# A decoder layer on one core: input loads on two queues, and four small roots moved from GpSimd to ScalarE and VectorE

## The chip, the core and the metric

The kernel runs on one core of a Trainium2 chip. The time is that of one execution on the device in microseconds (us), as the median of several runs. Engines are named as in the profile: PE (TensorE matmul), PEld (TensorE weight load), DVE (VectorE), ACT (ScalarE), POOL (GpSimd), SP (SyncE, which only issues transfers here). "ACTq" and "SPq" are the instruction queues of ACT and SP as far as they issue transfers.

## The reference, cut to what matters

x is 8 batches of 128 tokens with 128 channels, fp32. Three layers follow one another; each is applied to a layer norm of x and added to x:

```python
x = x + attn(_layernorm(x), ...)     # layer norm again inside, projections q k v beta, a scan over 128 tokens, out projection
x = x + xattn(_layernorm(x), ctx)    # relative-position attention over 120 context tokens, 16 heads
x = x + ffn(_layernorm(x), ...)      # router over 8 experts, top 2, and a shared expert
def _layernorm(x, eps=1e-5): return (x - mean) / sqrt(var + eps)
```

The change touches the first norm pair (before the scan) and the norm that opens the cross attention (after the scan).

## The kernel before, in words

Everything is written out by hand: one instruction stream for each engine, each in its own order, tied by semaphores. Tokens lie on the 128 partitions, xs is [128, 8 batches, 128 channels]. The batches go in two groups of GB = 4; g or h is the group.

**Start.** SP issues x in two transfers of 256 KB (L429), then wqkvb, ctxT, Wk and more weights on the same queue (L431 to L442). ACT issues cols (the bias and scale columns, L700) and ident (the identity matrix, L701) on its own queue, loads its Sqrt table (L728), waits for both, and makes four diagonal matrices of the biases (L732). PE waits for them and multiplies them by ones (L1448), which gives the bias rows; then it transposes the normed input z batch by batch (L1452), and projects k, beta, v and q (L1463). PE works its stream in order, so the transposes stand behind L1448. ACT copies the bias rows (L735) and evicts each group of transposes with scale and shift to nT (L739), which the projections need as their weights.

DVE makes, for each group, the statistics (L976, L981) and two values for each batch, v(1+eps)+eps^2 and v+eps, into lnv (L1011, L1013). POOL raises the 8 values of a group to the power -0.5 (L520), and DVE makes z with the result (L1019).

**Scan.** From about 20 us to 102 us DVE steps through the 128 tokens, four instructions each (L1090 to L1107), with POOL, PE and ACT beside it.

**Behind the scan.** PE makes the out projection in four banks (L1525). For each group DVE adds it to xs (L1168), and takes statistics (L976, and for group 0 also L981 and L985, var = v+eps). POOL raises var to -0.5 into rs (inverse_roots, L527), and DVE writes the normed batches to qn (normalise, L992). In the kernel before, the sum and the statistics of group 1 stand ahead of group 0's normalise on DVE. PE transposes qn (queries, L1534), ACT evicts it to qT (L837), PE projects the first head pair (hq_project(0), L1544) and only then transposes group 1. ACT switches its table to Exp at L907, ahead of L837. The heads' loop follows: positions (L1565), scores (L1585), exponentials (L876), values (L1617).

Of the kernel before, what the change touches and what calls it, by code (L numbers as in the profile page):

```python
# [5 lines left out]
B, T, C = 8, 128, 128  # L6
# [15 lines left out]
GB = 4  # L22
NG = B // GB
# [10 lines left out]
SCALE = float(C) ** -0.5  # L34
# [3 lines left out]
def layer(nc, x, ctxT, mask, w_qkvb, w_out, cols, rows, consts, Wq, Wk, WvT, WrT, Wo, head_w, rot_tab,  # L38
# [4 lines left out]
    ALU = mybir.AluOpType  # L43
    ACT = mybir.ActivationFunctionType
# [4 lines left out]
    with ctx:  # L49
# [3 lines left out]
        def sem(name):  # L53
            return ctx.enter_context(nc.semaphore(name))
# [4 lines left out]
        xs = sb("xs", [128, B, C])  # L59
        qn = sb("qn", [128, B, C])  # L60
# [10 lines left out]
        cols_s = sb("cols_s", [128, 8])  # L71
        maskadd = sb("maskadd", [128, B, J], bf16)
        mask_s = sb("mask_s", [128, B, J], u8)
        small = sb("small", [128, 16])
# [3 lines left out]
        rs = sb("rs", [128, B])  # L78
        var = sb("var", [128, B])
        neg_half = sb("neg_half", [128, B])  # L80
        lnv = sb("lnv", [128, 2, 2, GB])
        lnr = sb("lnr", [128, 2, 2, GB])
        base_scale = sb("base_scale", [128, B])
        base_shift = sb("base_shift", [128, B])
        ones = sb("ones", [128, 128])
# [104 lines left out]
               "Wr", "Wo", "tail", "mask", "up", "down", "pw", "share0", "share1", "share2"]}  # L190
        var_ready = sem("var_ready")
        rs_ready = sem("rs_ready")
        lnv_ready = sem("lnv_ready")
        lnr_ready = sem("lnr_ready")
        coef_ready = sem("coef_ready")
# [50 lines left out]
        qn_ready = sem("qn_ready")  # L246
# [179 lines left out]
        @block.sync  # L426
        def _(sp):
            for h in range(2):
                sp.dma_start(xs[:, h * GB:(h + 1) * GB, :],  # L429
                             x[h * GB:(h + 1) * GB, :, :].rearrange("b t c -> t b c")).then_inc(ld[f"x{h}"], 16)  # L430
            sp.dma_start(wqkvb_s, w_qkvb).then_inc(ld["wqkvb"], 16)  # L431
            sp.dma_start(ctxT_s, ctxT).then_inc(ld["ctx"], 16)
            sp.dma_start(Wk_s, Wk).then_inc(ld["Wk"], 16)
# [80 lines left out]
        def _(pool):  # L514
            nc.gpsimd.memset(neg_half[:, :], -0.5).then_inc(pool_own, 1)
            nc.gpsimd.memset(ones[:, :], 1.0).then_inc(ones_ready, 1)
            pool.wait_ge(pool_own, 1)
            for h in range(2):
                pool.wait_ge(lnv_ready, 2 * h + 2)
                nc.gpsimd.tensor_tensor(lnr[:, h, :, :].rearrange("p a b -> p (a b)"),  # L520
                                        lnv[:, h, :, :].rearrange("p a b -> p (a b)"),
                                        neg_half[:, :], ALU.pow).then_inc(lnr_ready, 1)

            def inverse_roots(i, g):

                pool.wait_ge(var_ready, i + 1)
                nc.gpsimd.tensor_tensor(rs[:, g * GB:(g + 1) * GB], var[:, g * GB:(g + 1) * GB],  # L527
                                        neg_half[:, 0:GB], ALU.pow).then_inc(rs_ready, 1)

# [102 lines left out]
                                            ALU.add).then_inc(base_ready, 1)  # L632
            products(NC - 2)
            products(NC - 1)
            for i in range(2):
                inverse_roots(i, i)
            pool.wait_ge(qn_ready, B)
            nc.gpsimd.tensor_tensor(xs[:, :, :], xs[:, :, :],
                                    rows_s[:, 2:3, :].to_broadcast([128, B, C]), ALU.add).then_inc(bias_added, 1)
# [57 lines left out]

        @block.scalar
        def _(act):
            act.dma_start(cols_s[:, :], cols).then_inc(ld["cols"], 16)  # L700
            act.dma_start(ident[:, :], consts[:, 0:128]).then_inc(ld["ident"], 16)  # L701

# [23 lines left out]

            act.wait_ge(ones_ready, 1)
            nc.scalar.activation(small[:, 4:5], ones[:, 0:1], ACT.Sqrt)  # L728
            act.wait_ge(ld["cols"], 16)
            act.wait_ge(ld["ident"], 16)  # L730
            for m in range(4):
                nc.scalar.activation(diag[:, m, :], ident[:, :], ACT.Identity,  # L732
                                     scale=cols_s[:, 2 + m:3 + m]).then_inc(diag_ready, 1)
            act.wait_ge(bias_ps, 1)
            nc.scalar.activation(bias_rows, ps[:, 7, :].rearrange("p (m c) -> p m c", m=4),  # L735
                                 ACT.Copy).then_inc(bias_ready, 1)
# [76 lines left out]
            def outputs_out(m):  # L813

                t0, t1 = BLOCKS[m]
                act.wait_ge(att_ps, m + 1)
                nc.scalar.activation(o_s[:, :, t0:t1],
                                     ps[:, OUT_BANKS[m % 2], 0:(t1 - t0) * DH]
                                     .rearrange("p (t i) -> p i t", i=DH), ACT.Copy).then_inc(att_ev, 1)

            for m in range(NC):
                if m + 2 < NC:
                    fill_values(m + 2)
                ctx_part_out(m)
                if m == 3:
                    act.wait_ge(coef_ready, 4)
                    for b in range(B):
                        nc.scalar.activation(xs[:, b, :], xs[:, b, :], ACT.Identity, scale=base_scale[:, b:b + 1],
                                             bias=base_shift[:, b:b + 1]).then_inc(scaled_ready, 1)
                if m:  # L830
                    outputs_out(m - 1)
            outputs_out(NC - 1)

            def queries_out(g):

                act.wait_ge(qnT_ps, g + 1)
                nc.scalar.activation(qT[:, g * GT:(g + 1) * GT], ps[:, MISC if g else FULL_BANKS[0], :],  # L837
                                     ACT.Copy).then_inc(qT_ready, 1)
# [65 lines left out]
                nc.scalar.activation(rt[:, 2, :, :], rt[:, 1, :, :], ACT.Exp).then_inc(route_exp, 1)  # L904

            act.wait_ge(small_ready, 1)
            nc.scalar.activation(small[:, 5:6], small[:, 1:2], ACT.Exp)  # L907
            queries_out(0)
            queries_out(1)
            for s in range(NP):  # L910
                if s and not SCORES < s <= VALUES:
# [50 lines left out]
        def _(dve):  # L962
# [3 lines left out]
            def own(ins):  # L966
                ins.then_inc(vec, 1)
                count[0] += 1

            def settle():  # L970

                dve.wait_ge(vec, count[0])

            def stats(src, b0, b1):
                for b in range(b0, b1):
                    own(nc.vector.bn_stats(st[:, b, :], src[:, b, :]))  # L976

            def aggregate(b0, b1):
                settle()
                for b in range(b0, b1):  # L980
                    own(nc.vector.bn_aggr(mv[:, b, :], st[:, b, :]))  # L981

            def variance(b0, b1):
                settle()
                nc.vector.tensor_scalar(var[:, b0:b1], mv[:, b0:b1, 1], LN_EPS, None, ALU.add).then_inc(var_ready, 1)  # L985
                norms[0] += 1

            def normalise(dst, src, b0, b1, n, ready=None):

                dve.wait_ge(rs_ready, n)  # L990
                for b in range(b0, b1):
                    ins = nc.vector.tensor_scalar(dst[:, b, :], src[:, b, :], mv[:, b, 0:1], rs[:, b:b + 1],  # L992
                                                  ALU.subtract, ALU.mult)
                    if ready is None:
                        own(ins)
                    else:
                        ins.then_inc(ready, 1)
# [1 line left out]

            nc.vector.memset(hist[:, 0:3, :, :], 0.0).then_inc(zero_ready, 1)  # L1000
            nc.vector.memset(hist[:, 3:RING, :, COLS - 1], 0.0).then_inc(zero_ready, 1)
            dve.wait_ge(ld["cols"], 16)
            nc.vector.tensor_scalar(small[:, 0:1], cols_s[:, 5:6], 0.5, None, ALU.mult)
            own(nc.vector.tensor_scalar(small[:, 1:2], cols_s[:, 6:7], SCALE, None, ALU.mult))
            for h in range(2):
                dve.wait_ge(ld[f"x{h}"], 16)
                stats(xs, h * GB, (h + 1) * GB)
                aggregate(h * GB, (h + 1) * GB)
                settle()
                v = mv[:, h * GB:(h + 1) * GB, 1]  # L1010
                nc.vector.tensor_scalar(lnv[:, h, 0, :], v, 1.0 + LN_EPS, LN_EPS * LN_EPS, ALU.mult,  # L1011
                                        ALU.add).then_inc(lnv_ready, 1)
                nc.vector.tensor_scalar(lnv[:, h, 1, :], v, LN_EPS, None, ALU.add).then_inc(lnv_ready, 1)  # L1013
            nc.vector.tensor_scalar(small[:, 3:4], cols_s[:, 7:8], SCALE, None, ALU.mult).then_inc(small_ready, 1)
            for h in range(2):
                dve.wait_ge(lnr_ready, h + 1)
                for bl in range(GB):
                    b = h * GB + bl
                    nc.vector.tensor_scalar(z[:, b, :], xs[:, b, :], mv[:, b, 0:1], lnr[:, h, 0, bl:bl + 1],  # L1019
                                            ALU.subtract, ALU.mult).then_inc(z_ready, 1)  # L1020
# [143 lines left out]
            for g in range(NG):  # L1164
                b0, b1 = g * GB, (g + 1) * GB
                dve.wait_ge(x2_ps, 2 * g + 2)
                two = xs[:, b0:b1, :].rearrange("p (a b) c -> p a (b c)", a=2)
                own(nc.vector.tensor_tensor(two, two, x2_rows(g), ALU.add))  # L1168
                settle()
                stats(xs, b0, b1)  # L1170
                if g == 0:
                    aggregate(b0, b1)
                    variance(b0, b1)
            normalise(qn, xs, 0, GB, 1, qn_ready)
            aggregate(GB, B)
            variance(GB, B)
            normalise(qn, xs, GB, B, 2, qn_ready)

            def with_positions(k):

# [648 lines left out]
```

## Time and profile before

| what | value |
|---|---|
| median of 3 runs | 309.72 us (309.7 to 310.79) |
| the profiled execution | 309.53 us, span of its instructions 307.7 us |
| PE busy | 274.7 us (89%) |
| DVE busy | 212.9 us (69%) |
| POOL busy | 190.4 us (62%) |
| ACT busy | 175.2 us (57%) |

The span is what the trace covers, from the first instruction to the last; the time of an execution has 1.8 us more around it. Times in the rows below are counted from the start of the span.

### The profile page before, as it was taken

The page shows a single profiled execution, that of the slowest core. Times are in us where ns is not written, and L with a number is a line of the kernel's source. Part 1 is how long each engine was busy: PE and PEld are TensorE (multiplying, and loading weights), DVE is VectorE, ACT ScalarE, POOL GpSimd, SP SyncE. Part 2 cuts the span into 40 slices and gives each one's busy share as a digit, 9 for nine tenths or more (in the row PEclk, how much of TensorE's full clock was granted, in tenths as well). Part 3 has the DMA queues.
Part 4 walks back from the last instruction along what each step waited for, and adds up shares of the span by engine and source line. Part 5 has one row for each costly group of instructions (what it writes and reads, how often), then busy time and mean ns, then how long its engine had stood idle before and what let it go on. Part 6 is the DMA issues. An engine that isn't in the chain of part 4 may idle for free.

```text
span 307.7 us, 7265 instructions
## 1 busy us (share of the span) xinstructions
PE 274.7 (89%) x2548; PEld 188.6 (61%) x2548; DVE 212.9 (69%) x866; ACT 175.2 (57%) x515; POOL 190.4 (62%) x208
## 2 busy tenths in 40 slices
PE   1975967899999938889999999998899999999997
PEld 0874424864555814466777777787766349944496
DVE  5689999999999474587556666788676467333411
ACT  3279543478455303479998989887873553233300
POOL 3149897996995023279878877899840399038500
PEclk9998699999999978999999999999999999999999
DMA  7820000000020082887456574566110940094001
GB/s 231 285 71 0 1 1 0 4 0 0 1 68 3 0 220 101 261 272 234 148 150 196 162 217 156 148 200 151 49 37 26 246 107 0 32 261 123 0 2 34
DMA packets 29157, 32.33 MB, mean 105 GB/s; under 512 B 5632, under 2 KB 21312, under 8 KB 29120
## 3 DMA queue, kind: packets, MB, share of 16 engines
q1 hardware_dynamic: 28832, 31.80, 35.2%
q8 instruction: 20, 0.33, 0.5%
q14 instruction: 17, 0.14, 0.2%
q10 hardware_dynamic: 288, 0.07, 0.1%
HBM read 21.40 MB, written 10.45 MB: 104 GB/s over the span
## 4 chain that ended last, share of the span: by engine, by line
PE 59%; DVE 28%; ACT 4%; issue 4%; POOL 4%; DMA 1%; DVEq 0%; POOLq 0%
PE ps L1668 8%; PE ps L1617 7%; PE ps L1651 6%; PE ps L1653 6%; PE ps L1565 5%; DVE ps L1098 5%; PE ps L1544 5%; PE ps L1439 5%; DVE ps L1101 5%; DVE ps L1090 4%; PE ps L1585 4%; PE ps L1605 4%; DVE region L1107 4%; PE ps L1501 2%; PE ps L1463 1%
## 5 line engine op out<-in xcount | busy, mean ns | idle before, releaser
L876 ACT ACTIVATE region<-region,nmax 128x120 f32<-128x120 f32 x128 | 48.9, 384 | 5.6 <-DVE nmax L1193 5.3
L645 POOL TENSOR_TENSOR region<-region,maskadd 128x480 f32<-128x480 f32 x32 | 41.9, 1332 | 12.1 <-DMA region<-rel_rows 12.1
L681 POOL TENSOR_TENSOR region<-region,hvo 128x512 f32<-128x512 f32 x22 | 27.4, 1277 | 15.4 <-DMA hvo<-pw_rows 12.9
L1314 DVE TENSOR_TENSOR region<-hk,ps 128x512 f32<-128x512 f32 x28 | 19.2, 684 | 24.1 <-ACT hk L888 24.1
L1617 PE MATMUL ps<-hvo,region 120*128 120x128 f32 x256 | 33.6, 281 | 1.0 <-DVE region L1216 0.9
L660 POOL TENSOR_TENSOR region<-region,rden 128x480 f32<-128x480 f32 x32 | 32.0, 1001 | 2.5
L888 ACT ACTIVATE hk<-ps 128x512 f32<-128x512 f32 x28 | 16.7, 595 | 29.4 <-PE ps L1653 29.4
L1098 DVE TENSOR_REDUCE ps<-ps 128x8 f32<-128x96 f32 x128 | 33.0, 258 | 0.0
L1617 PEld LDWEIGHTS ps<-hvo,region 120*128 120x128 f32 x256 | 30.7, 191 | 3.2 <-DVE region L1216 1.8
L1101 DVE TENSOR_TENSOR ps<-region,ps 128x80 f32<-128x80 f32 x128 | 30.7, 240 | 0.4 <-POOL region L565 0.3
L857 ACT ACTIVATE region<-ps 128x302 f32<-128x302 f32 x64 | 23.0, 413 | 13.4 <-PE ps L1565 13.4
L1090 DVE TENSOR_TENSOR ps<-region,ps 128x80 f32<-128x80 f32 x128 | 30.2, 236 | 0.0
L1186 DVE TENSOR_TENSOR region<-ps,region 128x480 f32<-128x480 f32 x32 | 20.8, 650 | 13.5 <-PE ps L1585 12.2
L1439 PE MATMUL ps<-region 128*120 128x512 f32 x64 | 28.9, 597 | 1.1 <-ACT hvo L721 1.1
L1651 PE MATMUL ps<-qT,region 128*128 128x512 f32 x56 | 28.8, 596 | 0.0
L1653 PE MATMUL ps<-qT,region 128*128 128x512 f32 x56 | 28.6, 592 | 0.0
L1107 DVE TENSOR_TENSOR region<-region,ps 128x64 f32<-128x64 f32 x129 | 27.5, 214 | 0.7 <-POOL region L586 0.6
L1565 PE MATMUL ps<-hr,region 64*32 64x151 f32 x1024 | 23.8, 295 | 2.4 <-DVE region L1201 1.2
L1668 PEld LDWEIGHTS ps<-hk,region 128*128 128x128 f32 x224 | 25.4, 192 | 0.5 <-issue 0.5
L1668 PE MATMUL ps<-hk,region 128*128 128x128 f32 x224 | 25.6, 276 | 0.0
L1216 DVE COPY region<-ps 120x512 f32<-120x512 f32 x26 | 17.9, 688 | 10.4 <-PE ps L1605 10.4
L876 ACT ACTIVATION_READ_ACCUMULATOR region<-region,nmax 128x1 f32 x128 | 24.1, 188 | 0.0
(164 smaller groups left out, 538.4 us busy)
## 6 DMA issues: line engine op xcount, KB each, us to landing
rel_rows<-region SPq DMA_DIRECT2D x32, 302.0 KB, 3.0
region<-rel_rows SPq DMA_DIRECT2D x64, 120.0 KB, 2.9
hvo<-pw_rows SPq DMA_DIRECT2D x8, 256.0 KB, 4.9
region<-in_W SPq DMA_DIRECT2D x2, 512.0 KB, 4.2
hvo<-pw_rows SPq DMA_DIRECT2D x4, 224.0 KB, 4.5
hvo<-pw_rows SPq DMA_DIRECT2D x4, 192.0 KB, 4.5
hvo<-pw_rows SPq DMA_DIRECT2D x4, 160.0 KB, 4.4
xs<-in_x SPq DMA_DIRECT2D x2, 256.0 KB, 3.6
```

What stands on the lines that cost most here:

```text
L645: nc.gpsimd.tensor_tensor(rel[:, m % 3, half, :, :].rearrange("p k (j b) -> p k j b", b=2), rel[:, m % 3, half, :, :].rearrange("p k (j b) ...
L876: ins = nc.scalar.activation(pbuf[:, k % 4, b, :], pbuf[:, k % 4, b, :], ACT.Exp, bias=nmax[:, c:c + 1], accum_out=rsum[:, c:c + 1])
L1090: return nc.vector.tensor_tensor(terms[:, :, :, c0:c0 + 5], hist[:, row(t - 3), :, :].rearrange("p i (a f) -> p i a f", a=2), kxp[:, 9 * t ...
L1098: return nc.vector.tensor_reduce(err[:, t % 2, :], terms[:, :, :, c0:c0 + 6], AXY, ALU.add)
L1101: return nc.vector.tensor_tensor(terms[:, :, t % 2, 5:5 + COLS], kb[:, (t // CH) % 2, t % CH, :, :], err[:, t % 2, :].unsqueeze(2).to_broa ...
L1107: return nc.vector.tensor_tensor(hist[:, row(t), :, 0:DH], hist[:, row(t - 1), :, 0:DH], terms[:, :, t % 2, 6:6 + DH], ALU.subtract)
L1439: nc.tensor.matmul(ps[0:J, bank, :], ctxT_s[:, a, :], VO[:, h, :], start=True, stop=True).then_inc(ctxp_ps, 1)
L1565: ins = nc.tensor.matmul(ps[q * IQ:(q + 1) * IQ, full_banks(u)[k], 0:2 * REACH] .rearrange("p (r b) -> p r b", b=2)[:, :, b], hqv[r:r + 64 ...
L1617: ins = nc.tensor.matmul(ps[:, Y_BANK, bl * C:(bl + 1) * C], pT[:, k % 4, bl, :], hvo[:, g * GB + bl, q, place * C:(place + 1) * C], start ...
L1651: nc.tensor.matmul(ps[:, bank, :], W1_s[:, i, :], qT[:, g * GT:(g + 1) * GT], start=True, stop=True)
L1653: nc.tensor.matmul(ps[:, bank + 1, :], W2_s[:, i, :], qT[:, g * GT:(g + 1) * GT], start=True, stop=True).then_inc(up_ps, 1)
L1668: ins = nc.tensor.matmul(ps[:, bank, col:col + C], hid(i)[:, tok], W3_s[:, i, :], start=(i == 0), stop=(i == UNITS - 1))
```

## The change

The input comes in four transfers of 128 KB: batches 0, 1 and 4, 5 on SP's queue, batches 2, 3 and 6, 7 on ACT's queue, where they stand ahead of cols and ident. In the first norm pair ACT takes a Sqrt of lnv in place, behind the four diagonal matrices of L732, and DVE takes the reciprocal into lnr; POOL does nothing there. In the norm behind the scan it is the same with var and rs; group 0's reciprocal and normalise stand ahead of group 1's statistics on DVE; group 0's root stands ahead of its eviction (L837) on ACT and group 1's root behind it, then the Exp of L907, then group 1's eviction. A Sqrt of one column is added ahead of the last outputs_out. DVE's wait for cols moves behind the statistics of both groups, and one unused scaling of cols (L1003) goes. The later norms keep POOL's power.

```diff
@@ -190,6 +190,7 @@
+        root_ready = sem("root_ready")
@@ -426,8 +427,8 @@  SP
             for h in range(2):
-                sp.dma_start(xs[:, h * GB:(h + 1) * GB, :],
-                             x[h * GB:(h + 1) * GB, :, :].rearrange("b t c -> t b c")).then_inc(ld[f"x{h}"], 16)
+                sp.dma_start(xs[:, h * GB:h * GB + 2, :],
+                             x[h * GB:h * GB + 2, :, :].rearrange("b t c -> t b c")).then_inc(ld[f"x{h}"], 16)
@@ -514,16 +515,11 @@  POOL
             nc.gpsimd.memset(ones[:, :], 1.0).then_inc(ones_ready, 1)
-            pool.wait_ge(pool_own, 1)
-            for h in range(2):
-                pool.wait_ge(lnv_ready, 2 * h + 2)
-                nc.gpsimd.tensor_tensor(lnr[:, h, :, :].rearrange("p a b -> p (a b)"),
-                                        lnv[:, h, :, :].rearrange("p a b -> p (a b)"),
-                                        neg_half[:, :], ALU.pow).then_inc(lnr_ready, 1)
 
             def inverse_roots(i, g):
 
                 pool.wait_ge(var_ready, i + 1)
+                pool.wait_ge(pool_own, 1)
@@ -632,8 +628,6 @@
             products(NC - 1)
-            for i in range(2):
-                inverse_roots(i, i)
@@ -697,6 +691,9 @@  ACT
+            for h in range(2):
+                act.dma_start(xs[:, h * GB + 2:(h + 1) * GB, :],
+                              x[h * GB + 2:(h + 1) * GB, :, :].rearrange("b t c -> t b c")).then_inc(ld[f"x{h}"], 16)
             act.dma_start(cols_s[:, :], cols).then_inc(ld["cols"], 16)
             act.dma_start(ident[:, :], consts[:, 0:128]).then_inc(ld["ident"], 16)
@@ -726,11 +723,25 @@
             nc.scalar.activation(small[:, 4:5], ones[:, 0:1], ACT.Sqrt)
+
+            def first_roots(h):
+
+                act.wait_ge(lnv_ready, 2 * h + 2)
+                nc.scalar.activation(lnv[:, h, :, :], lnv[:, h, :, :], ACT.Sqrt).then_inc(root_ready, 1)
+
+            def second_roots(g):
+
+                act.wait_ge(var_ready, g + 1)
+                nc.scalar.activation(var[:, g * GB:(g + 1) * GB], var[:, g * GB:(g + 1) * GB],
+                                     ACT.Sqrt).then_inc(root_ready, 1)
+
             act.wait_ge(ld["cols"], 16)
             act.wait_ge(ld["ident"], 16)
             for m in range(4):
                 nc.scalar.activation(diag[:, m, :], ident[:, :], ACT.Identity,
                                      scale=cols_s[:, 2 + m:3 + m]).then_inc(diag_ready, 1)
+            for h in range(2):
+                first_roots(h)
             act.wait_ge(bias_ps, 1)
@@ -829,6 +840,7 @@
                 if m:
                     outputs_out(m - 1)
+            nc.scalar.activation(small[:, 4:5], ones[:, 0:1], ACT.Sqrt)
             outputs_out(NC - 1)
@@ -904,8 +916,10 @@
             act.wait_ge(small_ready, 1)
+            second_roots(0)
+            queries_out(0)
+            second_roots(1)
             nc.scalar.activation(small[:, 5:6], small[:, 1:2], ACT.Exp)
-            queries_out(0)
             queries_out(1)
@@ -985,6 +999,11 @@  DVE
+            def reciprocals(dst, src, n, ready):
+
+                dve.wait_ge(root_ready, n)
+                nc.vector.reciprocal(dst, src).then_inc(ready, 1)
+
@@ -999,11 +1018,8 @@
-            dve.wait_ge(ld["cols"], 16)
-            nc.vector.tensor_scalar(small[:, 0:1], cols_s[:, 5:6], 0.5, None, ALU.mult)
-            own(nc.vector.tensor_scalar(small[:, 1:2], cols_s[:, 6:7], SCALE, None, ALU.mult))
             for h in range(2):
-                dve.wait_ge(ld[f"x{h}"], 16)
+                dve.wait_ge(ld[f"x{h}"], 32)
                 stats(xs, h * GB, (h + 1) * GB)
@@ -1011,8 +1027,11 @@
                 nc.vector.tensor_scalar(lnv[:, h, 1, :], v, LN_EPS, None, ALU.add).then_inc(lnv_ready, 1)
+            dve.wait_ge(ld["cols"], 16)
+            own(nc.vector.tensor_scalar(small[:, 1:2], cols_s[:, 6:7], SCALE, None, ALU.mult))
             nc.vector.tensor_scalar(small[:, 3:4], cols_s[:, 7:8], SCALE, None, ALU.mult).then_inc(small_ready, 1)
             for h in range(2):
+                reciprocals(lnr[:, h, :, :], lnv[:, h, :, :], h + 1, lnr_ready)
                 dve.wait_ge(lnr_ready, h + 1)
@@ -1166,15 +1185,20 @@
                 own(nc.vector.tensor_tensor(two, two, x2_rows(g), ALU.add))
-                settle()
-                stats(xs, b0, b1)
                 if g == 0:
+                    settle()
+                    stats(xs, b0, b1)
                     aggregate(b0, b1)
                     variance(b0, b1)
-            normalise(qn, xs, 0, GB, 1, qn_ready)
-            aggregate(GB, B)
-            variance(GB, B)
-            normalise(qn, xs, GB, B, 2, qn_ready)
+            for g in range(NG):
+                b0, b1 = g * GB, (g + 1) * GB
+                if g:
+                    settle()
+                    stats(xs, b0, b1)
+                    aggregate(b0, b1)
+                    variance(b0, b1)
+                reciprocals(rs[:, b0:b1], var[:, b0:b1], 3 + g, rs_ready)
+                normalise(qn, xs, b0, b1, g + 1, qn_ready)
```

## Rows read from the trace of the kernel before

**Rows 1.** The page: the chain that ended last, share of the span by engine

```profile
PE 59%; DVE 28%; ACT 4%; issue 4%; POOL 4%; DMA 1%; DVEq 0%; POOLq 0%
```

**Rows 2.** The chain of waits, first 9 us: start us, us, what

```profile
0.72 3.30 DMA xs<-in_x
...
5.75 3.25 POOL lnr L520 x2
```

**Rows 3.** Timeline of transfer issues: start us, us, engine line op, what

```profile
0.72 0.45 ACTq L700 DMA_DIRECT2D cols_s<-in_cols  x1
1.19 0.54 ACTq L701 DMA_DIRECT2D ident<-in_consts  x1
...
2.29 0.43 SPq L432 DMA_DIRECT2D region<-in_ctxT  x1
2.77 0.43 SPq L433 DMA_DIRECT2D region<-in_Wk  x1
```

**Rows 4.** Transfers: KB each, median us from issue to landing

```profile
region<-in_Wk SPq DMA_DIRECT2D x1, 512.0 KB, 6.1
...
region<-in_ctxT SPq DMA_DIRECT2D x1, 480.0 KB, 5.3
...
ident<-in_consts ACTq DMA_DIRECT2D x1, 64.0 KB, 3.7
```

**Rows 5.** DMA queues (q1 SP's, q10 ACT's): packets, MB, share; whole run, then 3.5 to 3.8 us

```profile
q10 hardware_dynamic: 288, 0.07, 0.1%
...
q1 hardware_dynamic: 133, 0.07, 74.4%
q10 hardware_dynamic: 70, 0.03, 38.6%
```

**Rows 6.** Timeline, 5 to 11 us: start us, us, engine line op, xcount [idle before <-releaser]

```profile
5.01 1.28 ACT L732 ACTIVATE hvo<-ident,cols_s 128x128 f32<-128x128 f32 x4 [1.76 <-DMA ident<-in_consts]
...
6.43 2.04 PE L1448 MATMUL ps<-hvo,ones 128*128 128x512 f32 x2 [6.43 <-ACT hvo L732]
...
8.27 2.40 PE L1452 MATMUL ps<-ident,hvo 128*128 128x128 f32 x8
...
9.03 1.12 DVE L1019 TENSOR_SCALAR hvo<-xs,mv,lnr 128x128 f32<-128x128 f32 x4 [0.49 <-POOL lnr L520]
9.37 0.78 ACT L739 ACTIVATE hvo<-ps,cols_s 128x512 f32<-128x512 f32 x1 [0.26 <-PE ps L1452]
...
10.46 4.41 PE L1463 MATMUL ps<-region,hvo 128*128 128x128 f32 x32
```

**Rows 7.** Timeline, 108 to 118 us

```profile
108.34 0.69 DVE L1168 TENSOR_TENSOR xs<-xs,ps 128x512 f32<-128x512 f32 x1 [4.43 <-PE ps L1525]
...
110.39 0.17 DVE L985 TENSOR_SCALAR var<-mv 128x4 f32<-128x4 f32 x1
110.46 0.68 DVE L1168 TENSOR_TENSOR xs<-xs,ps 128x512 f32<-128x512 f32 x1
...
111.97 1.10 DVE L992 TENSOR_SCALAR qn<-xs,mv,rs 128x128 f32<-128x128 f32 x4
112.35 1.24 PE L1534 MATMUL ps<-ident,qn 128*128 128x128 f32 x4 [4.14 <-DVE qn L992]
...
113.63 0.60 ACT L837 ACTIVATE qT<-ps 128x512 f32<-128x512 f32 x1 [7.69 <-PE ps L1534]
...
114.38 2.04 PE L1544 MATMUL ps<-qT,Wq_s 128*128 128x512 f32 x2 [0.78 <-ACT qT L837]
...
116.21 1.06 PE L1534 MATMUL ps<-ident,qn 128*128 128x128 f32 x4
```

**Rows 8.** Small pieces of work: line engine op, count: ns min/median/max

```profile
L907 ACT ACT_TABLE_LOAD  x1: 1283/1283/1283, 104.4 to 104.4; - x1
...
L1210 DVE RECIPROCAL rden<-rsum x2: 164/166/169, 135.5 to 137.1; 128x4 f32<-128x4 f32 x2
```

**Rows 9.** Windows: busy us of PE, PEld, DVE, ACT, POOL, then granted clock, DMA share, GB/s

```profile
112.00:113.00 1.00, 0.65 (x3) 0.50 (x3) 1.00 (x6) 0.00 (x0) 0.00 (x0) 0.50 0.98 273
```

## The prediction

> **What bounds the kernel now.** I read the page first: its chain that ended last [rows 1] is PE for 59% and DVE for 28%, with POOL at 4% and DMA at 1%. So the change works on small shares, and what matters is where in the chain they sit. The scan in the middle is DVE's own and is not touched; it starts when the projections are done, so what moves the projections moves everything behind them by as much. Only two short stretches are left to cost: the start, up to the first projection, and the norm behind the scan.
>
> In the start the chain of waits [rows 2] goes x (3.30 us), statistics, POOL's two powers (3.25), z, transposes, projections. A change that speeds up x and removes POOL's powers looks worth two us by that. But a second chain runs beside it with almost no slack, and the timeline shows it [rows 6]: ident lands, L732 starts at 5.01, L1448 at 6.43, and the transposes, which stand behind L1448 on PE, at 8.27. Group 0's transposes follow L1448 without a gap: they waited for PE. Group 1's waited for z, which was written from 9.03 to 10.15, and the first projection starts at 10.46. I call the start of L1448 T (6.43); the first projection is at T + 4.03.
>
> **The start, with T given.** L1448 holds PE for 8.27 - 6.43 = 1.84 us. Group 0's four transposes end about 9.33, at T + 2.90, just ahead of L739 at 9.37 [rows 6]. L739 takes 0.78, which gives T + 3.72. From an eviction's end to the matmul that has it as weights pass 114.38 - 114.23 = 0.15 [rows 7]. So the first projection can't start before T + 3.87. Is z ready for that now? ACT takes the roots right behind L732, 0.14 ahead of T; a root of 8 columns takes at most the 0.32 us of one of L732's four, the reciprocal 0.17 [rows 8], a group of z 1.12. Both groups: -0.14 + 0.32 + 0.17 + 1.12 + 0.17 + 1.12 = T + 2.76. Group 1's last transpose has its turn on PE only at about T + 3.3. So POOL's 3.25 us leave the chain, but what they uncover is T: the gain is 4.03 - 3.87 = 0.16 us. DVE's later wait for cols and the scaling that goes (one tiny instruction) hide in the wait for the roots. Nothing on POOL gets earlier work from this: its next instruction waits for the scaled keys.
>
> **Where T goes.** T is the landing of ident plus 1.51: 1.19 + 3.7 = 4.9 [rows 3, 4], then L732 and L1448. Two transfers are put in front of cols and ident on ACT's queue. Issues there are 0.47 us apart (0.72, 1.19 [rows 3]), so ident is issued at about 2.2, not 1.19. That is at least 1.0 us, if issue to landing stays at 3.7.
>
> It should not stay. Before, ident had only 4 KB of cols ahead of it on its queue, and shared the DMA engines with x, whose packets are 512 B like its own. q10 moved 288 packets in the whole run [rows 5], which is cols and ident alone: 128 rows each and 16 more for the semaphore. In 3.5 to 3.8 us q1 moved 133 packets and q10 70: a queue gets its share by packets, one of its own for one or two of the other. Now ACT's queue has 256 rows of x twice, 128 of cols and 128 of ident, 768 packets, and ident is the last. While they go by, one for one, SP's queue passes 768 of its own: 512 of x (the other half), the 128 of wqkvb and the 128 of ctxT, which are 2 KB and 3.75 KB each, because both carry one row for each partition. So ident lands no sooner than ctxT did: 2.29 + 5.3 = 7.6 us. The bytes that have gone by then are the same as before. With two of SP's packets for one of ACT's, or with a late start of ACT's queue, it is the landing of Wk: 2.77 + 6.1 = 8.9 [rows 3, 4]. I take the middle, 8.2: the landing comes 3.3 us later (2.7 to 4.0). Nothing hides it: L732, L1448 and both transposes queue behind it, and the roots too, as they stand behind L732 on ACT. x itself is not hurt enough to matter: its second half shares with wqkvb's packets only at the end.
>
> The start therefore costs 3.3 - 0.16 = **+3.1 us** (2.5 to 3.8).
>
> The page "DMA: Bandwidth & Descriptors" of the Trainium skill, in "Queues, rings and completion order", says that an engine goes round the queues that have work and drains a whole packet, typically 9 to 17 descriptors, before it switches. If ident's 8 rows on one engine went in one such turn, it would take four turns of ACT's queue against three or four of SP's, and the landing would lie between wqkvb's and ctxT's; that is the second rival below.
>
> **The norm behind the scan.** Before, group 0's var is written at 110.56, the sum of group 1 ends at 111.14, and group 1's statistics hold DVE until group 0's normalise starts at 111.97 [rows 7]. Now ACT's root is done by 110.56 + 0.32 = 110.9, under the sum. The reciprocal runs 111.1 to 111.27 and normalise starts at 111.29: 0.68 earlier. PE's transposes (112.35), the eviction (113.63) and L1544 (114.38) follow by the same 0.68, and so do the transposes of group 1 (116.21, now 115.53), which come behind L1544 on PE. Does group 1's z hold that? DVE is free at 112.39. Statistics, aggregate and variance of group 0 took from 109.03 to 110.56, so group 1's var is there at 113.9. Root 0.32, reciprocal 0.17, normalise 1.10 give 115.5, and the last transpose needs it at about 116.1. The Exp table load, until now hidden behind the last output, comes at 114.2 and takes 1.28 [rows 8]: done at 115.5, ahead of group 1's eviction at 116.6. The added Sqrt meets the table that ACT has loaded for the norms of the scan, and ACT idles there: nothing. The heads' loop starts 0.68 us earlier, and its chain is PE's [rows 1], so **-0.7 us**. If the loop waited for something else (the positions' transfers), it would be 0; if half of PE's slow clock stayed behind (it is at 0.50 there [rows 9], which is 1.2 GHz, after PE had idled), some tenths would be lost.
>
> **The sum.** +3.1 - 0.7 = +2.4 us on the profiled execution's 309.53, so 311.9; on the median of 309.72 it is 312.1. I say 312.0. The landing alone decides: the change breaks even when ident lands 0.86 us later than now, at 5.8.
>
> **Rivals.** (1) The queues share by bytes or ident keeps its 3.7 us: then it lands between 5.5 and 5.9, 0.6 to 1.0 later, and the sum is -0.3 to +0.1: 309.2 to 309.9, not slower. For it: in the trace ident, issued beside x, took little longer (3.7 us) than x (3.30). Against it: the counts of packets in 3.5 to 3.8 us, and that equal packets can't tell the two rules apart there. 20%. (2) The queues take turns by whole transfers: ident lands at 6.2 to 7.6, the sum is +0.4 to +1.8: 310.8 in the middle. For it only that rows show nothing against turns. 15%. (3) The gain behind the scan does not come (the Exp load or group 1's root in the way, or transfers that bind the loop), with ident late as forecast: +3.1, 312.8. 10%. (4) Ident is not late at all, because x in halves drains sooner: -0.9, 308.8, still not faster than 0.5%. 3%. The forecast itself: 52%, 311.4 to 312.9.
>
> 0.5% is 1.5 us, about what a measurement of this kernel can tell from no change. Slower by more: the forecast and (3), and the top of (2), 0.64. Faster by more needs 308.2, below every case: 0.03. The rest, 0.33. The range leaves out the low end of (1) and (4): 309.6 to 313.1.
>
> **What would show it.** In the changed profile: L732 starts at 8.3 (7.7 to 9.0), not 5.0; L1448 9.7; the first projection 3.9 us behind it; the scan's first step later by 3; DVE idle from about 7 us until then, ahead of the reciprocal, with ACT's root as what ends it. Behind the scan: normalise starts about 1 us after the sum's start of group 1 (0.83, was 1.51), the transposes as much earlier, and the table load of L907's successor lies between the two evictions with idle time behind it. The forecast is wrong if L732 starts before 6.5.

## The result, and where the time went

The changed kernel takes 313.63 us as the median of five runs (312.22 to 314.59), against 309.72: the ratio is 1.0115, with a 95% interval of 1.0095 to 1.0134. It is slower by 2.9 to 4.2 us. The forecast had the side and the main mechanism right and the size too small: 312.0, with 313.1 as the upper end.

The profiled execution of the changed kernel took 313.63 us, its span is 311.8 us against 307.7. The chain of waits of its first 24 us (start us, us, what), which answers to [rows 2]:

```profile
2.28 0.03 issue
2.31 6.53 DMA ident<-in_consts
...
8.92 1.28 ACT hvo L741 x4
10.21 0.14 issue
10.34 2.05 PE ps L1472 x2
12.39 1.71 PE ps L1476 x8
...
14.21 4.66 PE ps L1487 x32
18.87 0.91 PE ps L1497 x8
```

x, the statistics and the roots are gone from the chain. It now runs through one transfer of 64 KB, ident, which lands 6.53 us after its issue, at 8.84. Of the transfers on SP's queue one matters for what follows (KB, us from issue to landing; before it was 5.3 [rows 4]):

```profile
region<-in_ctxT SPq DMA_DIRECT2D x1, 480.0 KB, 6.4
```

The changed kernel's L741, L1472, L1476 and L1487 are L732, L1448, L1452 and L1463 of before [rows 6]. The bias rows' matmul starts at 10.34 instead of 6.43, the first projection at 14.21 instead of 10.46: 3.75 us later.

What stood ready while they waited is in the timeline of the same stretch (start us, us, engine line op, count, idle before and releaser):

```profile
3.81 0.87 DVE L990 BATCH_NORM_STATS2 st<-xs 128x6 f32<-128x128 f32 x4 [2.26 <-DMA xs<-in_x]
...
6.67 0.16 DVE L1029 TENSOR_SCALAR lnv<-mv 128x4 f32<-128x4 f32 x1
...
8.92 1.28 ACT L741 ACTIVATE hvo<-ident,cols_s 128x128 f32<-128x128 f32 x4 [4.63 <-DMA ident<-in_consts]
10.10 0.29 ACT L730 ACTIVATE lnv<-lnv 128x8 f32<-128x8 f32 x2
...
10.33 0.20 DVE L1005 RECIPROCAL lnr<-lnv 128x8 f32<-128x8 f32 x1 [2.64 <-ACT lnv L730]
```

Both groups' statistics were done at 6.8 us, and the roots came at 10.1, since they stand behind L741 on ScalarE. With the new split VectorE starts on x 0.2 us earlier (3.81 against 4.04), and nothing used it; 0.2 us is also what this start differs between kernels that load x as before (3.72 in experiment 4).

The norm behind the scan, in the timeline of the changed kernel, answers to [rows 7]:

```profile
112.34 0.69 DVE L1187 TENSOR_TENSOR xs<-xs,ps 128x512 f32<-128x512 f32 x1 [4.43 <-PE ps L1549]
...
114.64 0.20 ACT L735 ACTIVATE var<-var 128x4 f32<-128x4 f32 x1 [6.22 <-DVE var L999]
...
115.06 0.17 DVE L1005 RECIPROCAL rs<-var 128x4 f32<-128x4 f32 x1
...
115.66 1.24 PE L1558 MATMUL ps<-ident,qn 128*128 128x128 f32 x4 [3.46 <-DVE qn L1011]
...
118.03 1.28 ACT L922 ACT_TABLE_LOAD   x1
...
119.52 1.06 PE L1558 MATMUL ps<-ident,qn 128*128 128x128 f32 x4
...
120.62 0.60 ACT L849 ACTIVATE qT<-ps 128x512 f32<-128x512 f32 x1 [1.09 <-PE ps L1558]
```

From the first sum to the first transpose pass 115.66 - 112.34 = 3.32 us, before 112.35 - 108.34 = 4.01 [rows 7]: 0.69 gained. The Exp table load now lies between the two evictions and ends at 119.31, 1.3 us before the second one.

Three rows of the kernel before that were not shown yet, from its chain of waits, are needed for the rest:

```profile
14.88 0.90 PE ps L1473 x8
...
117.35 1.41 PE ps L1565 x64
...
208.53 1.14 PE ps L1585 x16
209.67 0.03 issue
209.69 0.67 DVE region L1186
```

And the rows of the changed kernel that answer to them:

```profile
120.67 1.78 PE ps L1589 x64
...
212.24 1.13 PE ps L1609 x16
213.37 0.37 issue
213.74 0.67 DVE region L1210
```

The projections take from 14.21 to 18.87 = 4.66 us, before from 10.46 to 14.88 = 4.42: +0.24. The first positions take 1.78 instead of 1.41: +0.37. In the heads' loop VectorE starts one sum 0.37 us behind the scores it waits for, before 0.03: +0.34. The sum on the two executions is 3.75 + 0.24 - 0.69 + 0.37 + 0.34 = 4.0 of the 4.1 us between the spans.

The +0.24 is a matter of PE's pace. The projections' matmuls run slowly at first and about twice as fast later: in the kernel before PE does 7 of them in 11 to 12 us and 11 in 12 to 13; in the changed kernel 6 in 15 to 16 us and 11 in 16 to 17, busy throughout. So the pace doubles about 1.5 us behind the first projection before and 1.8 us behind it now, and what lies ahead of that runs at the lower pace. The granted clock reads 1.00 in all four windows, so it is not shown that the clock is behind this.

### The profile page after: what moved, and what is told of

Its sections match the earlier page's. It is cut to its first block, busy times and chain, and to the rows that moved or that the text cites. A ratio compares the mean times of both kernels' runs of the same rounds, so it can differ in the third digit from the quotient of the medians.

```text
span 311.8 us, 7275 instructions
## 1 busy us (share of the span) xinstructions
PE 275.2 (88%) x2548; PEld 189.4 (61%) x2548; DVE 213.5 (68%) x869; ACT 175.8 (56%) x520; POOL 185.1 (59%) x204
## 4 chain that ended last, share of the span: by engine, by line
PE 59%; DVE 26%; ACT 4%; issue 4%; POOL 3%; DMA 2%; ACTq 0%; DVEq 0%; POOLq 0%
PE ps L1692 8%; PE ps L1641 7%; PE ps L1675 6%; PE ps L1677 6%; PE ps L1589 5%; DVE ps L1117 5%; PE ps L1568 5%; PE ps L1463 5%; DVE ps L1120 5%; DVE ps L1109 4%; PE ps L1609 4%; PE ps L1629 4%; DVE region L1126 4%; PE ps L1525 2%; DMA ident<-in_consts 2%
## 5 line engine op out<-in xcount | busy, mean ns | idle before, releaser
L1463 PE MATMUL ps<-region 128*120 128x512 f32 x64 | 28.9, 597 | 1.1 <-ACT hvo L718 1.1
```

The lines of the kernel that those rows point to most:

```text
L1463: nc.tensor.matmul(ps[0:J, bank, :], ctxT_s[:, a, :], VO[:, h, :], start=True, stop=True).then_inc(ctxp_ps, 1)
```

## The experiments

Each was timed in several runs beside the kernel before; ratios are against it, with their 95% intervals. Line numbers of a profile are those of its own kernel.

**1. The split alone** (`split_only`). The kernel before with:

```diff
 SP
-                sp.dma_start(xs[:, h * GB:(h + 1) * GB, :], ...
+                sp.dma_start(xs[:, h * GB:h * GB + 2, :], ...
 ACT
+            for h in range(2):
+                act.dma_start(xs[:, h * GB + 2:(h + 1) * GB, :], ...
             act.dma_start(cols_s[:, :], cols).then_inc(ld["cols"], 16)
 DVE
-                dve.wait_ge(ld[f"x{h}"], 16)
+                dve.wait_ge(ld[f"x{h}"], 32)
```

> The kernel before with the input in four transfers on two queues and nothing else of the change. Theory P (queues share the DMA engines by packets, so ident waits for SP's large packets): as in the changed kernel ident lands about 8.8 us, L1448's matmul starts at 10.3 against 6.4, the first projection 3.87 us behind it at 14.2, against 10.46: +3.7 us, and with the longer stretch at PE's half clock 313 to 314 us. Rival R (the roots that stand behind the diagonals on ScalarE cost the start, not the split): POOL's powers are back here, so the first projection would be near 10.5 to 11 and the time 309.7 to 310.3.

Measured: 313.99 us, ratio 1.0136 (1.011 to 1.0163). Two rows of its timeline (the second is cut at the end of the window asked for, behind 25 of the 32 matmuls):

```profile
10.47 2.05 PE L1451 MATMUL ps<-hvo,ones 128*128 128x512 f32 x2 [10.47 <-ACT hvo L735]
...
14.33 3.84 PE L1466 MATMUL ps<-region,hvo 128*128 128x128 f32 x25
```

The bias matmul is at 10.47, the first projection 3.86 us behind it, with POOL's powers in their old place. The split alone costs all that the change costs, and rival R is out.

**2. The change without the split** (`all_but_split`): x in two transfers on SP, wait for 16.

> The whole change but with x in two transfers on SP and cols and ident alone on ScalarE's queue, as before. Theory P: ident lands at 4.9 again, L1448's place starts at 6.4, the first projection at 10.3 (-0.16), the norm behind the scan gives -0.7; together -0.85 us, 308.9 us, some tenths less if the half clock of PE takes a part back. Rival R (roots behind the diagonals cost the start): the first projection stays late, above 11, and the time at or above 310.

Measured: 309.41 us, ratio 0.9967 (0.9953 to 0.9981), so 0.6 to 1.5 us faster, which takes in the 0.85 that was expected. Rival R would have had it at 310 or above. In its timeline:

```profile
6.27 2.04 PE L1469 MATMUL ps<-hvo,ones 128*128 128x512 f32 x2 [6.27 <-ACT hvo L738]
...
10.13 4.06 PE L1484 MATMUL ps<-region,hvo 128*128 128x128 f32 x32
```

**3. The start's roots alone** (`start_roots_only`): from the kernel of 2, the norm behind the scan and the Exp as before.

> The kernel before with only the first norm pair's roots on ScalarE and reciprocals on VectorE. POOL's 3.25 us leave the chain, but L1448 sets T: first projection at T + 3.87 instead of T + 4.03, so -0.16 us, 309.5 us, no change that can be measured. If instead POOL's powers were what the start waits for, about 1.5 us would be gained: 308.2 us.

Measured: 309.78 us, ratio 1.0006 (0.9986 to 1.0026): no change. The interval is 1.2 us wide, so it rules out the gain of 1.5 us and says nothing of the 0.16. POOL's 3.25 us stood in the chain of waits, and to take them out gained nothing.

**4. The norm behind the scan alone** (`norm_behind_scan_only`): from the kernel of 2, POOL's powers, the wait for cols and the scaling as before.

> The kernel before with only the norm behind the scan changed (roots on ScalarE, reciprocals on VectorE, group 0's rows ahead of group 1's statistics). The transposes of group 0 come 0.7 us sooner after the first sum (3.32 us against 4.01). Full pass-through: 309.0 us. Rival: PE's clock rises at the same moment as before, so that more of the positions' matmuls run at half clock and 0.3 to 0.4 us of the 0.7 are given back: 309.4 us.

Measured: 308.8 us, ratio 0.9955 (0.994 to 0.997), 0.9 to 1.9 us faster, somewhat more than the 0.7 us expected; where the rest comes from is open. Its start says something about experiment 3 as well:

```profile
6.31 2.04 PE L1473 MATMUL ps<-hvo,ones 128*128 128x512 f32 x2 [6.31 <-ACT hvo L744]
...
10.17 4.86 PE L1488 MATMUL ps<-region,hvo 128*128 128x128 f32 x32
```

With POOL's powers the first projection is here also 3.86 us behind the bias matmul. VectorE started on x at 3.72 in this execution, at 4.04 in that of before, whose 4.03 us came with the later x. So the 0.16 us of the forecast are not a gain of the roots; they lie within what x's landing differs between two executions.

**5. cols and ident ahead of x on ScalarE's queue** (`consts_first`). The changed kernel with:

```diff
+            act.dma_start(cols_s[:, :], cols).then_inc(ld["cols"], 16)
+            act.dma_start(ident[:, :], consts[:, 0:128]).then_inc(ld["ident"], 16)
             for h in range(2):
                 act.dma_start(xs[:, h * GB + 2:(h + 1) * GB, :], ...
-            act.dma_start(cols_s[:, :], cols).then_inc(ld["cols"], 16)
-            act.dma_start(ident[:, :], consts[:, 0:128]).then_inc(ld["ident"], 16)
```

> The changed kernel with ScalarE's queue in the order cols, ident, x, x. Theory P: ident has only x's 512 B packets beside it and lands at about 4.9 as before; first projection near 10.3; total -0.85 us against the kernel before: 308.9 us. What ident gains x loses: the second halves land about 0.5 us later, which the statistics can take, since z is wanted by PE only at about 8.3. If the split itself (not ident's place) cost the time, it stays at 313.

Measured: 314.15 us, ratio 1.0147 (1.0122 to 1.0172). This expectation was wrong: the time is that of its last sentence, as if the split itself cost it. By my own theory it should not have been written so. The chain of waits and the timeline of that kernel:

```profile
2.14 6.85 DMA xs<-in_x
...
9.02 0.88 DVE st L990 x4
```

```profile
4.62 1.28 ACT L741 ACTIVATE hvo<-ident,cols_s 128x128 f32<-128x128 f32 x4 [0.46 <-DMA ident<-in_consts]
```

ident was in time (4.62) and the last part of x took its place, landing at 8.99. With SP's queue as in the changed kernel, what is last on ScalarE's queue lands at about 9 us, be it ident (8.84) or x (8.99).

**6. Small packets first on SP's queue** (`small_first`). The changed kernel with three lines moved on SP; ScalarE's queue is untouched, ident last:

```diff
+            sp.dma_start(hw_s[:, :], head_w).then_inc(ld["tail"], 16)
+            sp.dma_start(Wg_s[:, :], Wg).then_inc(ld["tail"], 16)
+            sp.dma_start(mask_s[:, :, :], mask).then_inc(ld["mask"], 16)
             sp.dma_start(wqkvb_s, w_qkvb).then_inc(ld["wqkvb"], 16)
...
-            sp.dma_start(mask_s[:, :, :], mask).then_inc(ld["mask"], 16)
...
-            sp.dma_start(hw_s[:, :], head_w).then_inc(ld["tail"], 16)
-            sp.dma_start(Wg_s[:, :], Wg).then_inc(ld["tail"], 16)
```

> The changed kernel with the order on SP's queue alone changed: head_w (64 B a packet), Wg (32 B) and the mask (960 B) stand ahead of wqkvb, ctxT and Wk. ScalarE's queue is as in the changed kernel, ident last. Theory P (shares by packets): while ident's and cols' packets go by, SP passes small packets, so ident lands at 5.2 to 6.2 instead of 8.84, the first projection is at 10.6 to 11.6, and the time 309.2 to 310.3 us. Rival B (shares by bytes, or ident delayed only by its own queue): the order on SP's queue changes nothing for ident, it lands near 8.8 again, 313 us or more.

Measured: 309.94 us, ratio 1.0005 (0.999 to 1.002). The chain of waits:

```profile
2.29 3.44 DMA ident<-in_consts
...
7.24 2.05 PE ps L1472 x2
9.29 1.71 PE ps L1476 x8
...
11.10 4.27 PE ps L1487 x32
```

ident takes 3.44 us instead of 6.53 with nothing changed on its own queue or in its issue (2.29 and 2.31). Neither a share by bytes nor a delay by its own queue gives this. Turns of whole transfers would, since three small transfers then stand between; that rival is met by the packets themselves, below. The counts of the changed kernel in 5 to 6 us and in 6 to 7 us (queue, packets, MB, share) show the same directly:

```profile
q1 hardware_dynamic: 78, 0.26, 83.2%
q10 hardware_dynamic: 68, 0.02, 8.1%
```

```profile
q1 hardware_dynamic: 107, 0.33, 85.4%
q10 hardware_dynamic: 88, 0.03, 10.3%
```

ScalarE's queue got nearly a packet for each of SP's, and with it 0.02 MB while SP moved 0.26.

How large one turn is, the starts of the single packets in the trace of the changed kernel show. Between 7.20 and 7.71 us six of ident's rows of 512 B start in each 0.17 us (7.231, 7.238, 7.242, 7.272, 7.312, 7.326; then 7.400, 7.407, 7.412, 7.441, 7.481, 7.495; then the same again). 0.17 us is about what one 4 KB row of SP's queue takes (0.16), and ident's rows follow each other singly at that distance, not in bunches of eight. So a turn is one row. The trace doesn't say on which of the 16 DMA engines a packet ran; six rows at a time fit six engines that still had rows of ident while the others were done with it. They are why the count for both queues is no longer one for one at the end: in 7 to 8 us q10 moved 37 packets and q1 96. q10's last packet of all starts at 8.46, and ident counts as landed at 8.84: the landing follows the slowest of them.

The Trainium skill, "DMA: Bandwidth & Descriptors" (section "Queues, rings and completion order"), has the engines go round the queues at the boundaries of packets; this case agrees, with 78 packets against 68. The page has a packet hold 9 to 17 descriptors typically. Here the turns are of one row each, 0.17 us apart, and the measurement decides.

**7. ident, cols, then x on ScalarE's queue** (`ident_cols_x`), and **8. x whole on SP, ScalarE's queue ident, cols** (`ident_front`).

> The changed kernel with ScalarE's queue in the order ident, cols, x, x. ident is issued at 0.72 instead of 1.19 and lands at about 4.4; L1448's place starts at 5.95 and the first projection at 9.8 (3.87 later): -0.64 us on the start, -0.7 behind the scan: 308.4 us. It falls short if cols, now second, becomes what L732 waits for (it landed at 3.6 when it was first) or if group 1's x is so late that z is: then 308.9.

> The whole change but x in two transfers on SP, and ScalarE's queue in the order ident, cols. As the kernel with ident, cols, x, x, but without the split: if the split brings nothing, both give the same time, 308.4 us, within 0.2; if the split speeds up x enough to matter this one is slower by up to 0.5.

Measured: 314.32 us for the first, ratio 1.0148 (1.0132 to 1.0165), so its expectation was as wrong as that of 5 and for the same reason: x stands last, and already its first transfer on this queue lands only at 8.46. 309.12 us for the second, ratio 0.9979 (0.9966 to 0.9992), 0.7 above what was expected. There cols, now second, is what L738 waits for, at 4.91, as the first expectation had feared for its own kernel:

```profile
4.91 1.28 ACT L738 ACTIVATE hvo<-ident,cols_s 128x128 f32<-128x128 f32 x4 [1.64 <-DMA cols_s<-in_cols]
```

**9. cols behind x on SP's queue** (`cols_on_sp`). The changed kernel with the 4 KB of cols moved from one queue to the other.

> The changed kernel with cols (4 KB, 128 packets of 32 B) moved from ScalarE's queue to SP's, behind x. Theory P (a packet of one queue for a packet of the other, whatever their size): ident then has 512 packets of x ahead of it on its queue instead of 640, and SP passes 128 large packets fewer before it lands; at the 107 packets per us of q1 in the stretch 6 to 7 us that is 1.2 us: ident lands at 7.4 to 7.9 instead of 8.84, of it 0.5 at most from its earlier issue. Time 312.2 to 312.9. Rival B (shares by bytes): 4 KB less ahead of it is nothing; ident lands 0.5 us earlier at most (its issue), 8.3 or later, 313.2.

Measured: 310.99 us, ratio 1.002 (1.0001 to 1.0038); one of its twelve executions took 553.91 us and is not in the ratio. That is below the 312.2 to 312.9 that were expected. ident takes 4.4 us from issue to landing and L741 starts at 6.29:

```profile
6.29 1.28 ACT L741 ACTIVATE hvo<-ident,cols_s 128x128 f32<-128x128 f32 x4 [2.52 <-DMA ident<-in_consts]
```

ident lands 2.6 us earlier, twice what I had put down. Moving 4 KB rules a share by bytes out once more. The size comes out, as I saw only afterwards, if the turns are counted on both queues: ScalarE's queue has 128 packets fewer, and 128 of SP's turns meanwhile are cols' own small ones, so 256 large packets fewer go by; at 107 in a us that is 2.4. The packets in the two traces bear it out: when ScalarE's queue was done, SP's had started 406 rows of 1.5 KB or more in the changed kernel and 151 here, 255 fewer.

**10. cols ahead of x on SP, ident alone on ScalarE's queue** (`cols_ahead_on_sp`).

> An attempt at a version that beats both: x whole in two transfers on SP, cols ahead of it on SP, ident alone on ScalarE's queue; roots and order of rows as in the change. ident is issued at 0.72 and lands 2.9 us or so later at 3.6 (that is what it took in the kernel with ident ahead of cols), cols at 3.3; L1448's matmul starts at 5.3 to 5.7 instead of 6.43. x lands 0.5 us later, so that z (not L1448) may set the first projection: 9.3 to 9.6 against 10.46. With -0.7 behind the scan 308.0 to 308.4 us. Rival: x is what the start then waits for and the gain of the start is 0.5 or less: 308.7.

Measured: 310.38 us, ratio 1.0005 (0.9985 to 1.0025). The bias matmul starts at 4.24, earlier than expected, and the first projection nevertheless at 10.21:

```profile
4.24 2.05 PE L1469 MATMUL ps<-hvo,ones 128*128 128x512 f32 x2 [4.24 <-ACT hvo L738]
...
7.91 2.51 PE L1473 MATMUL ps<-ident,hvo 128*128 128x128 f32 x8 [1.62 <-DVE hvo L1035]
```

Its rival held: with the constants out of the way x sets the start. It is also about 1 us slower than the kernel of 2, with the first projection at nearly the same time (10.21, 10.13). In the two profiled executions most of it is PE's pace: from the first projection to the end of that stretch pass 4.84 us here and 4.06 there, and the first positions take 1.92 and 1.46. PE idles for 1.62 us ahead of its transposes here, and its pace doubles about 2 us later (in 11 to 12 us it does 7 matmuls here and 11 there). That the idle time is the reason was not tried.

**11 and 12. One and two instructions more for VectorE** (`pad_one`, `pad_two`): the kernel of 2 with a memset of one column, or two, at the head of VectorE's stream.

> The change without the split, with one memset of one column more at the head of VectorE's stream (992 instead of 991 instructions). In all kernels with 991 the stretch of the heads' loop from the 2041st to the 2101st matmul takes 8.2 us, in those with 988 to 990 it takes 7.9. Theory F (a stall of VectorE that comes with where its stream stands, not with what the change does): one instruction more shifts or removes the stall; the stretch may be 7.9 again, or the 0.35 us sit elsewhere. Rival G (a consequence of the earlier or later norm): it stays 8.2 in the same place, 309.2 us as without the memset.

> As the kernel with one memset more, with two (993 instructions). Theory F: the stretch differs again between 7.9 and 8.2 us or the stall moves to another wait of VectorE. Rival G: 8.2 us in the same place.

Measured: 308.79 us, ratio 0.9947 (0.9926 to 0.9968), and 308.89 us, ratio 0.9952 (0.9934 to 0.9971). The chain of waits in the loop, of the kernel without and then with one memset:

```profile
208.44 0.36 issue
208.80 0.67 DVE region L1207
```

```profile
208.79 0.02 issue
208.81 0.67 DVE region L1208
```

The stall goes with one instruction more, so rival G is out. In the profile it is time in which VectorE waited for nothing that is shown. It holds over all profiles of this case: in the eight kernels whose VectorE stream has 991 instructions the stall is 0.36 to 0.39 us, in the six with 988, 989, 990, 992 or 993 it is 0.02 to 0.04. So it goes with the length of VectorE's stream and not with what the change computes; what exactly stands behind it was not tried. The kernels of 2, 4, 8, 11 and 12 measure faster than both kernels of the case, by 0.2 to 0.5% against the kernel before.

## Why the prediction was right or wrong

- **That the start is two chains with no slack, and that the constants' chain sets it: right.** The first projection stands 3.86 or 3.87 us behind the bias matmul in the changed kernel and in experiments 1, 2 and 4 (T + 3.87 in the forecast). It holds where x is in time; in 5, 7 and 10 x sets the start.
- **That the powers' removal gains nothing to speak of: right** (experiment 3). The 0.16 us given to it are not its gain (experiment 4).
- **That ident lands late because the queues share by packets: right** (experiments 6 and 9, and the packet counts). The step that was mis-sized is its landing: I took the middle between the landings of ctxT and Wk in the kernel before, 8.2; it was 8.84, at the upper end, so the start cost +3.75 and not +3.1. Two things stand behind it. First, the landings were read from the trace of before, and SP's own transfers come later in the changed kernel too: ctxT, issued at 2.23, lands 6.4 us later, at 8.6 and not at 7.6, and ident 0.2 us behind it. "The bytes that have gone by then are the same as before" did not hold: by 7.6 us all queues had moved 1.58 MB, before 1.75. Second, one packet for one gives the lower end only: when ScalarE's queue was done with its 832 packets (with those for the semaphores), SP's had started 992, among them 99 of 4 KB, which is Wk's size, and 51 of 1.5 KB, which stand behind Wk. In the six kernels with a part of x on ScalarE's queue this ratio is 1.19 to 1.36.
- **The norm behind the scan: right** (-0.69, forecast -0.68), with the Exp load and group 1's root out of the way.
- **The range failed for what I had put down as "some tenths" or not at all:** +0.24 in the projections, +0.37 in the first positions, +0.34 for VectorE's stall, together 0.95, beside the 0.6 of the landing; the forecast was +2.4 and the spans differ by 4.1. The first two come with PE's slower pace. In the positions it is the granted clock: it reads 0.50 in 116 to 117 us and 1.00 in 118 to 119 before, with the positions from 117.35 on; in the changed kernel it still reads 0.60 over 121 to 122, with the positions from 120.67 on. The first positions take 1.41 to 2.27 us in the 14 profiles of this case, and both norms are found at both ends: 1.46 and 2.27 in experiments 2 and 9, which have the new one, 1.44 and 2.27 in experiments 1 and 3, which have the old one. So the +0.37 does not go with the new norm; with one profile for each kernel it isn't shown how much of it is chance of an execution. The profile of before had the shortest (1.41), and I made the sum against it without widening the range by this. The stall could not be seen from the trace before.
- Rivals 1 and 4 (ident in time) fell with the landing at 8.84. Rival 2 (turns of whole transfers, ident ahead of ctxT) fell with it as well, since ident landed behind ctxT, and with the single rows 0.17 us apart. Rival 3 fell with the 0.69.

## What to carry to other kernels

Before a transfer is put in front of another on a second queue, list what that queue's last transfer is needed for, and count packets, not bytes: its landing comes no sooner than when the other queue has passed as many packets as stand ahead of it, at the other queue's sizes, and here that queue passed 1.19 to 1.36 times as many. A wait that the chain of waits names (POOL's powers, 3.25 us) may have a second chain right beside it; read the timeline at the point where both meet before a gain is booked. And when a sum is made against one profiled execution, ask which of its parts another execution would show longer.

## What was not expected of the hardware

A transfer's time to landing went with the packet sizes on the other queue: 6.53 us against 3.44 for the same 64 KB issued at the same time, with three small transfers moved forward there (experiment 6). The two queues took turns row by row: ident's rows of 512 B started 0.17 us apart, about the time of one 4 KB row of the other queue. A stream of VectorE longer by one instruction of one column was 0.34 us faster in one wait of the loop (experiments 2 and 11).
